# Two-layer graph attention: paired loads of heads 0 and 1, a second staging tile, later masks and W, and float32r turns

## The edit

Heads 0 and 1 are loaded together (64 columns, 256 bytes a row) by one transfer each for q, k and v. W is loaded after head 2's loads and turned in step 15 as a score-slot unit that VectorE copies. The second half of head 1 is staged in `parts[0]`, no longer behind the replication of the first; its replication goes ahead of adjacency tiles 8 and 9; GpSimd's split of head 2 waits for that replication. In steps 0 to 3 ScalarE makes all copies of turned groups. The prep units of heads 2 to 7 move to odd steps, and they and the first turns read and write float32r, with an identity in that type.

```diff
-    PREP_STEPS = {1: (0, 1), 2: (11, 12)}
-    PREP_STEPS.update({h: (FIRST_STEP[h] - NB + 2, FIRST_STEP[h] - NB + 4) for h in range(3, HEADS)})
+    PREP_STEPS = {1: (0, 1), 2: (11, 13)}
+    PREP_STEPS.update({h: (FIRST_STEP[h] - NB + 3, FIRST_STEP[h] - NB + 5) for h in range(3, HEADS)})
+    W_STEP = 15
...
+        if k == W_STEP:
+            u.append(("w", k))
...
+    SCARCE = 4
     def by_dve(s, u):
-        return u in DVE_UNITS[s % len(DVE_UNITS)]
+        return s >= SCARCE and u in DVE_UNITS[s % len(DVE_UNITS)]
...
-            raw = [[sb0(f"raw_{n}{b}", [P, NT, HD]) for n in "qkv"] for b in range(2)]
+            raw_pair = [sb0(f"raw_{n}", [P, NT, 2, HD]) for n in "qkv"]
+            raw = [[t[:, :, b, :] for t in raw_pair] for b in range(2)]
...
+        def landed(sems, h):
+            return (sems[0], 16 * (h // 2 + 1)) if h % 2 == 0 or h == 1 else (sems[1], 16 * (h // 2))
...
+        def staging(h, i):
+            return parts[0][:].rearrange("p a r d -> p (a r d)") if (h, i) == (1, 1) else stage[:]
...
+            def load_pair(n, src, landed):
+                sp.dma_start(raw_pair[n][:].rearrange("p t b d -> p t (b d)"), src[:, :, 0:2 * HD]).then_inc(landed, 16)
...
-                                     stage[r * HD:(r + 1) * HD, :].bitcast(F32)).then_inc(replicated, 16)
+                                     staging(h, i)[r * HD:(r + 1) * HD, :].bitcast(F32)).then_inc(replicated, 16)
...
-            load_q(0)
+            load_pair(0, xt_dram, q_in[0])
             load_adj(0)
             load_adj(1)
-            load_qk(1)
-            sp.dma_start(w_raw[:], W.rearrange("(t p) d -> p t d", p=P)).then_inc(w_landed, 16)
             load_adj(2)
             load_adj(3)
-            load_v(0)
-            load_adj(4)
-            load_adj(5)
-            load_v(1)
-            load_adj(6)
-            load_adj(7)
+            load_pair(2, vt_dram, v_in[0])
+            for t in range(4, 8):
+                load_adj(t)
             replicate(1, 0)
+            replicate(1, 1)
             load_adj(8)
             load_adj(9)
-            replicate(1, 1)
             load_qk(2)
+            sp.dma_start(w_raw[:], W.rearrange("(t p) d -> p t d", p=P)).then_inc(w_landed, 16)
...
+            nc.gpsimd.tensor_copy(ident_r[:], ident[:]).then_inc(const_made, 1)
...
+            pool.wait_ge(replicated, 256)
             split(2)
...
-                    mm = pe.transpose(score_ps[:, slot, t * P:(t + 1) * P],
-                                      parts[i][:, t, :, :].bitcast(F32).rearrange("p a b -> p (a b)"), ident[:])
+                    mm = pe.transpose(score_ps[:, slot, t * P:(t + 1) * P].bitcast(F32R),
+                                      parts[i][:, t, :, :].rearrange("p a b -> p (a b)"), ident_r[:])
...
+            def turn_w(slot, n):
+                take_unit(n)
+                pe.wait_ge(w_landed, 16)
+                for it in range(KT):
+                    for ot in range(KT):
+                        mm = pe.transpose(score_ps[:, slot, it * D + ot * P:it * D + (ot + 1) * P],
+                                          w_raw[:, ot, it * P:(it + 1) * P], ident[:])
+                mm.then_inc(unit_filled, 1)
...
-            nc.scalar.dma_start(raw[0][1][:], kt_dram[:, :, head_cols(0)]).then_inc(k_in[0], 16)
+            nc.scalar.dma_start(raw_pair[1][:].rearrange("p t b d -> p t (b d)"), kt_dram[:, :, 0:2 * HD]).then_inc(k_in[0], 16)
...
-            act.wait_ge(wt_turned, 1)
-            nc.scalar.copy(wt[:].rearrange("p a b -> p (a b)"), turn_ps[2][:]).then_inc(wt_copied, 1)
...
-                else:
+                elif h > 1:
                     dve.wait_ge(replicated, (h - 1) * 256 + i * 128)
-                nc.vector.tensor_copy(stage[:], score_ps[:, slot, :]).then_inc(unit_emptied, 1)
+                nc.vector.tensor_copy(staging(h, i), score_ps[:, slot, :]).then_inc(unit_emptied, 1)
+
+            def take_w(slot, n):
+                dve.wait_ge(unit_filled, n + 1)
+                nc.vector.tensor_copy(wt[:].rearrange("p a b -> p (a b)"), score_ps[:, slot, 0:KT * D]).then_inc(unit_emptied, 1)
```

More of the change, by code:

```diff
@@ L191, in build @@
             w_raw = sb0("w_raw", [P, KT, D])
+            ident_r = sb0("ident_r", [P, P], F32R)
             with ExitStack() as masking:
@@ L233, in build @@
         x_landed, w_landed = sem("x_landed"), sem("w_landed")
-        wt_turned, wt_copied = sem("wt_turned"), sem("wt_copied")
         x_added, stats_made, aggregated = sem("x_added"), sem("stats_made"), sem("aggregated")
@@ L388, in _ @@
         def _(sp):
+            def load_pair(n, src, landed):
+                sp.dma_start(raw_pair[n][:].rearrange("p t b d -> p t (b d)"), src[:, :, 0:2 * HD]).then_inc(landed, 16)
             def load_q(h):
-                sp.dma_start(raw[h % 2][0][:], xt_dram[:, :, head_cols(h)]).then_inc(q_in[h % 2], 16)
+                sp.dma_start(raw[h % 2][0], xt_dram[:, :, head_cols(h)]).then_inc(q_in[h % 2], 16)
             def load_k(h):
-                sp.dma_start(raw[h % 2][1][:], kt_dram[:, :, head_cols(h)]).then_inc(k_in[h % 2], 16)
+                sp.dma_start(raw[h % 2][1], kt_dram[:, :, head_cols(h)]).then_inc(k_in[h % 2], 16)
             def load_v(h):
@@ L397, in load_v @@
                     sp.wait_ge(pv_done, (LAST_STEP[h - 2] + 1) * PVG)
-                sp.dma_start(raw[h % 2][2][:], vt_dram[:, :, head_cols(h)]).then_inc(v_in[h % 2], 16)
+                sp.dma_start(raw[h % 2][2], vt_dram[:, :, head_cols(h)]).then_inc(v_in[h % 2], 16)
             def load_adj(t):
@@ L504, in split @@
                 b = h % 2
-                pool.wait_ge(q_in[b], 16 * (h // 2 + 1))
-                pool.wait_ge(k_in[b], 16 * (h // 2 + 1))
+                pool.wait_ge(*landed(q_in, h))
+                pool.wait_ge(*landed(k_in, h))
                 for i in range(2):
@@ L590, in turn_first @@
                 for t in range(8):
-                    mm = pe.transpose(banks[t // 4][:, (t % 4) * P:(t % 4 + 1) * P],
-                                      dst[:, t, :, :].bitcast(F32).rearrange("p a b -> p (a b)"), ident[:])
+                    mm = pe.transpose(banks[t // 4][:, (t % 4) * P:(t % 4 + 1) * P].bitcast(F32R),
+                                      dst[:, t, :, :].rearrange("p a b -> p (a b)"), ident_r[:])
                 mm.then_inc(first_filled, 1)
@@ L630, in turn @@
                         pe.wait_ge(dve_copied, dves(ps, pu))
-                elif u == 2:
-                    pe.wait_ge(wt_copied, 1)
-                else:
+                elif u < 2:
                     pe.wait_ge(far_q, u + 1)
@@ L670, in prepare @@
                         prep(i, *unit("prep", k), (h - 1) * 4 + i * 2 + 2)
+                    if k == W_STEP:
+                        turn_w(*unit("w", k))
                 for op in PE_ORDER.split():
@@ L682, in pv_body @@
                 if g == 0 and s == FIRST_STEP[head_of(s)]:
-                    pe.wait_ge(v_in[b], 16 * (head_of(s) // 2 + 1))
+                    pe.wait_ge(*landed(v_in, head_of(s)))
                 for q in range(4):
@@ L688, in pv_body @@
                 mm.then_inc(pv_done, 1)
-            pe.wait_ge(const_made, 5)
+            pe.wait_ge(const_made, 6)
             for i in range(WARM):
@@ L702, in _ @@
             turn_first(3, turn_banks)
[L704 to L709, removed]
             for s, c in ((0, 2), (0, 3), (1, 0), (1, 1)):
@@ L938, in root_var @@
                 if c == 0:
-                    act.wait_ge(const_made, 5)
+                    act.wait_ge(const_made, 6)
                 nc.scalar.activation(rstd[:, c * CT:(c + 1) * CT], mean_var[:, c * CT:(c + 1) * CT, 1], ACT.Ln,
@@ L1126, in step @@
                         prep(k)
+                    elif kind == "P" and k == W_STEP:
+                        take_w(*unit("w", k))
                     elif kind == "C" and by_dve(k, i):
```

## The computation

```python
# N = 2048 nodes, 256 features, 8 heads of 32; adj is (2048, 2048) int32
def layer0(x1, x2, v, adj):                 # per head h
    scores = q @ k.T                        # q = x1 * 32**-0.5, k = x2
    scores = where(adj > 0, scores, -9e15)
    return softmax(scores) @ v              # heads joined
def layer1(h, adj, W):
    Wh = h @ W.T
    sim = Wh @ Wh.T / (norms * norms.T + 1e-8)
    alpha = softmax(where((adj > 0) | eye, sim, -inf))
    return alpha @ Wh
x = layernorm(x + layer0(x, x2, v, adj))
x = layernorm(x + layer1(x, adj, W))
```

## Where the time went without the edit

| what | value |
|---|---|
| time, median of 3 | 762.99 us |
| profiled execution: its time, its span | 763.5 us, 761.7 us |
| TensorE busy | 715.7 us (94%) |
| VectorE busy | 622.0 us (82%) |
| ScalarE busy | 565.8 us (74%) |
| GpSimd busy | 165.9 us (22%) |
| one copy of a turned group (128x512) | VectorE 684 ns, ScalarE 603 ns |
| one exponential (128x2048) | ScalarE 2021 ns |

### Its profile

The page is one execution under the profiler, slowest core; times in us unless marked ns, Lnnn a source line. Parts: engine busy times, 40 slices in busy tenths (PEclk is TensorE's granted clock), DMA queues, the critical chain, the costliest instruction groups (busy, mean ns, idle before and its releaser), DMA issues. The chain is left out here.

```text
span 761.7 us, 16162 instructions
## 1 busy us (share of the span) xinstructions
PE 715.7 (94%) x6120; PEld 568.6 (75%) x6120; DVE 622.0 (82%) x1091; ACT 565.8 (74%) x860; POOL 165.9 (22%) x203
## 2 busy tenths in 40 slices
PE   6789999999999999999999999999977999989895
PEld 5558777777787787777777777777646998979785
DVE  4978998988989889899988988989455768767666
ACT  4659998898899899889899988988659745425111
POOL 3039971101101100110110000025561221212221
PEclk9989999999999999999999999999998999999999
DMA  9983417502430350270242032665200000000000
GB/s 274 302 210 119 159 59 195 96 16 57 140 69 6 84 163 15 57 194 15 57 120 62 2 70 50 145 127 122 46 1 0 1 1 28 1 28 2 1 28 29
DMA packets 97372, 60.03 MB, mean 79 GB/s; under 512 B 85264, under 2 KB 89616, under 8 KB 95248
## 3 DMA queue, kind: packets, MB, share of 16 engines
q1 hardware_dynamic: 95232, 58.73, 30.2%
q10 hardware_dynamic: 2064, 0.26, 0.3%
HBM read 25.43 MB, written 10.49 MB: 47 GB/s over the span
## 5 line engine op out<-in xcount | busy, mean ns | idle before, releaser
L638 PE MATMUL turn_ps<-ident,prob 128*128 128x128 f32 x2048 | 260.0, 273 | 0.1
L874 ACT ACTIVATE prob<-prob,neg_max 128x2048 f32<-128x2048 f32 x128 | 257.6, 2021 | 1.2 <-DVE neg_max L1069 1.2
L638 PEld LDWEIGHTS turn_ps<-ident,prob 128*128 128x128 f32 x2048 | 236.4, 141 | 26.5 <-issue 0.6
L882 ACT COPY pt<-turn_ps 128x512 f32<-128x512 f32 x360 | 193.8, 603 | 63.5 <-PE turn_ps L638 62.2
L618 PE MATMUL score_ps<-k_hl,q_hl 128*128 128x512 f32 x512 | 185.7, 445 | 12.1 <-DVE neg_max L1069 6.8
L1069 DVE CUSTOM_DVE_ANT_0 prob<-score_ps,mask,neg_max 128x1024 f32<-128x1024 f32 x128 | 164.3, 1284 | 32.0 <-PE score_ps L618 18.4
L1069 DVE CUSTOM_DVE_ANT_0 prob<-score_ps,mask 128x1024 f32<-128x1024 f32 x128 | 155.7, 1216 | 3.1 <-PE score_ps L618 2.8
L686 PE MATMUL o_ps<-pt,raw_v 128*32 128x256 f32 x2048 | 125.9, 386 | 0.3 <-DVE pt L1096 0.3
L618 PEld LDWEIGHTS score_ps<-k_hl,q_hl 128*128 128x128 f32 x512 | 77.8, 192 | 46.4 <-DVE neg_max L1069 34.8
L1096 DVE COPY pt<-turn_ps 128x512 f32<-128x512 f32 x152 | 98.6, 684 | 15.9 <-PE turn_ps L638 13.2
L686 PEld LDWEIGHTS o_ps<-pt,raw_v 128*32 128x32 f32 x2048 | 60.3, 110 | 57.6 <-issue 25.5
(11 more groups left out here) (124 smaller groups left out, 591.2 us busy)
## 6 DMA issues: line engine op xcount, KB each, us to landing
adj_in<-in_adj SPq DMA_DIRECT2D x12, 1024.0 KB, 6.6
mask_kept<-mask SPq DMA_DIRECT2D x16, 512.0 KB, 5.0
q_hl<-stage SPq DMA_DIRECT2D x56, 128.0 KB, 2.3
k_hl<-stage SPq DMA_DIRECT2D x56, 128.0 KB, 2.4
attn<-in_adj SPq DMA_DIRECT2D x4, 1024.0 KB, 9.2
raw_q<-in_x SPq DMA_DIRECT2D x8, 256.0 KB, 5.8
raw_v<-in_v SPq DMA_DIRECT2D x8, 256.0 KB, 3.4
x_raw<-in_x SPq DMA_DIRECT2D x1, 2048.0 KB, 9.7
```

Source lines behind the costliest of these rows:

```text
L638: mm = pe.transpose(turn_ps[bank_of(s, u)][:, j * P:(j + 1) * P], prob[:, (s % 2) * QT + i, (g * TG + j) * P:(g * TG + j + 1) * P], ident[:])
L874: nc.scalar.activation(prob[:, slot, :], prob[:, slot, :], ACT.Exp, bias=neg_max[:, r, 1:2], scale=-1.0, accum_out=row_sum[:, r:r + 1]).th ...
L882: nc.scalar.copy(pt[:, g * TG:(g + 1) * TG, i * P:(i + 1) * P], turn_ps[bank_of(s, u)][:].rearrange("p (a b) -> p a b", a=TG)).then_inc(ac ...
```

## A guess before measuring

TensorE was taken to bound the kernel after 50 us, so time could be won mainly before that: 7 to 9 us saved there, plus perhaps 1 or 2 from float32r turns, giving 754 us (749 to 759.5).

## On the chip

Change in run time: -0.38%.

The changed kernel takes 760.73 us (median of seven runs, 759.47 to 761.7) beside 763.34 us for the kernel before on the same chip: a ratio of 0.9962, with a 95% interval of 0.995 to 0.9974. It is faster by 2.6 us, where 9 were forecast.

What follows compares the result with a forecast made beforehand.

Steps and rivals of the forecast that it cites:

- they stay off the path: GpSimd's masks, begun at 50.42 us before, should begin no later and so cost no time.
- The way to no gain: Start to step 7: pairs delay adjacency tiles, replication lands at 53 us as before, masks 8 and 9 delay step 7; 766 us.
- The gain at the start: First 50 us: head 1's first score unit moves from 53.12 us to 44 to 46 us.
- the sum: Whole kernel: 7 to 9 us saved, plus perhaps 1 or 2 from turns in float32r.
- W in step 15: Step 15: turning W there, which removes TensorE's 3.3 us wait for W at the start, costs 1 us.
- paired loads: Start of the kernel: loading heads 0 and 1 as pairs costs about 1 us.
- the second staging tile: Head 1's second half goes into another tile, which takes out VectorE's 3.57 us wait.
- 3.57 us wait: First 50 us: VectorE waits for replication of head 1's first half, as both halves use one staging tile; the change removes it.
- ScalarE ... has room: Steps 0 to 3: ScalarE, busy 1.48 us in 40 to 50 us, can take copies from VectorE.
- nine copies: Steps 0 to 3: moving nine copies of 684 ns to ScalarE takes some 5 to 6 us from VectorE.
- float32r turns: Turns done in float32r bring perhaps 1 or 2 us more; no row shows their rate.

## Review

### Why the prediction missed

The prediction was 754 us (749 to 759.5); the kernel takes 760.73 us. The direction was right, the size was not. Below, the lead at a step is how much earlier than in the kernel before VectorE starts its first masking of that step; where TensorE's lead is meant, it is read from the start of a score unit.

**What failed: "they stay off the path", said of GpSimd's masks.** The reason given was that they would begin no later than 50.42 us. They did not: they began at 50.29. But everything else came earlier, and their chain of 28 instructions of 1.92 us still ended at 106.28 us (106.38 before). The kernel before reached the first use of the last of them, at step 11, at 109.12 us, so it had 2.7 us to spare, and no change that leaves the end of this chain where it was can bring more than about that much past step 11. The changed kernel arrived with a lead of 5.78 us and left with 2.81. This is the main cause of the missing time: with a quarter of GpSimd's mask work replaced by a memset (the masking of those columns is left out), and nothing else touched, the chain ended at 97.1 us, the lead left step 11 at 5.75 us, and the ratio to the kernel before was 0.9927 (0.9914 to 0.994) instead of 0.9962, some 5.6 us won instead of 2.6 to 2.9. As a counter-test, returning step 3's copies to VectorE raised the lead at step 10 to 6.31 us with the whole masks, and it still left step 11 at 2.42, ratio 0.9959.

**Why the chain did not start earlier with the rest.** Before, GpSimd was released by VectorE's mask 7, made by 50.33 us. In the changed kernel that mask was ready at 43.53 us, but the load of tile 8, which the change puts behind the transfers of head 1's second half, was issued at 44.32 us instead of 36.23, and GpSimd waited for it until 50.29 us. So the near-equal starts, 50.29 and 50.42, have different causes, and the new order of transfers took away up to 6.8 us that the chain could have gained. No run put the loads back ahead, so what that would bring stays open.

**The way to no gain named the right engine at the wrong place.** It had masks 8 and 9 hold up step 7, because their loads come later. Their loads did come later, but these masks are first used in step 8, at 80.44 us, and were made by about 66 us; at steps 6 to 9 the lead stays at 5.67 us. It was the last tile of the chain, not the first, that came too late.

**The gain at the start was sized too high.** Head 1's first score unit was put at 44 to 46 us, from 53.12, and this alone is the 7 to 9 us of the sum; the 1 us for W in step 15, named beside it, was not taken off. The unit came at 46.75 us, so TensorE, which sets the pace from there on, had a lead of 6.37 us. (The 7.84 us of VectorE's lead at step 5 are no measure of it: VectorE had fewer copies to make and ran ahead of TensorE.) The paired loads cost 2.03 us at the first masking instead of 1 (1.98 to 3.02 in seven traces that run the same code up to there); 1.37 us of it is that ScalarE could start on k only at 7.13 us instead of 5.76. With W's wait gone, 2.17 us were back by step 1.

**A right gain for a wrong reason: the second staging tile.** The 3.57 us wait for the first tile was to go because the second half has a tile of its own. With that tile taken out again (in a kernel in which VectorE also made masks 13 and 14 and step 3's copies) VectorE did not wait either, copied the second half at 36.67 us, and the kernel was no slower (758.2 us beside 759.24). The wait went because the transfers ahead of the replication were done: 9.95 MB in 7,330 packets by 30 us, instead of 8.50 MB in 13,565. How much of that is due to the paired loads and how much to W's later place was not separated. The Trainium skill, "DMA: Bandwidth & Descriptors", Specifications, puts the smallest transfer at line rate at 512 bytes. The rows agree as far as they go, at 128 and 256 bytes: 332 GB/s instead of 283 with half the packets (means over the first 30 us, the adjacency tiles' large transfers included).

**A loss that was not in the sum: 0.70 us in step 5.** The prediction judged that "ScalarE ... has room" from a stretch where the kernel before stood still (1.48 us busy in 40 to 50 us). Once the stall was gone ScalarE was busy 9.50 of 10 us in 50 to 60 us, with VectorE at 5.89, though VectorE makes no mask in that stretch; in the kernel before, ScalarE was already busy 9.19 us of the same ten. (The nine copies moved to it were put at 5 to 6 us of VectorE's time; at 684 ns each they are 6.2.) TensorE waited for one of ScalarE's copies and its lead fell from 6.38 to 5.68 us; with step 3's copies given back to VectorE it did not fall (6.20 and 6.22).

**The small terms.** W in step 15 was put at 1 us and took 1.33 (0.60 us of turns, then 0.73 us of waiting for VectorE's copy). The float32r turns were put at 1 to 2 us: a prep unit fell from about 1.08 to 0.88 us, and with the move to odd steps, from which it was not separated, the lead grew 1.32 us from step 17 to 63. Together, 6.37 less 0.70 less 1.33 plus 1.32 is 5.7 us, close to the 5.6 us measured with GpSimd's masks cut short; so even without the wait at step 11 the 9 us forecast were out of reach.

### What to carry to other kernels

Before a sum is made of what a faster start brings, list the chains that run beside it at their own rate, and for each take its end and the first use of its result. As long as the chain does not start earlier too, the smallest distance between them is the most that can come through, and here it stood in the trace of before: 50.42 + 55.96 = 106.38 us, used at 109.12. Then ask what starts the chain and whether the change moves that: here the new order of transfers put the load of tile 8 at 44.32 us, while the mask that the chain also waits for was ready at 43.53. An engine's room is to be read from a stretch in which it works at the full pace, not from one in which all wait; and work moved onto an engine whose next step others wait for, as the two masks given to VectorE were, is paid for nearly in full (2.22 of 2.44 us). A lead is to be read on the engine that sets the pace: VectorE showed 7.84 us where TensorE had 6.38.

### What the runs showed of the hardware

GpSimd needed 1.92 us for 512 columns of the mask (int32 compared, bfloat16 written), VectorE 1.22 us for 2,048: per column GpSimd took 6.3 times as long (4 x 1.92 / 1.22). The Trainium skill, "GPSIMD Engine Reference", section 4.1 (Engine selection), calls elementwise work with one input roughly line-rate on GpSimd. This trace differs for this operation, and the measurement decides; a float32 pass over 512 columns (the rounding of q and k to float32r) took GpSimd 0.62 us. A memset of the same 512 columns of the mask took 0.52 us, so it is not the writing that costs.

The eight 128x128 turns of a prep unit took 0.87 to 0.89 us as float32r and 1.04 to 1.09 us as float32, at a granted clock of 1.00.
